# A patch stage that splits only the query and key weights, with the other weights split between gram heads

**Profile.** The page is one execution under the profiler, slowest core; times in us unless marked ns, Lnnn a source line. Parts: engine busy times, 40 slices in busy tenths (PEclk is TensorE's granted clock), DMA queues, the critical chain, the costliest instruction groups (busy, mean ns, idle before and its releaser), DMA issues. The chain is left out here.

```text
span 1341.0 us, 24901 instructions
## 1 busy us (share of the span) xinstructions
PE 994.2 (74%) x8476; PEld 717.0 (53%) x8477; DVE 809.1 (60%) x2046; ACT 560.1 (42%) x1016; POOL 511.6 (38%) x363
## 2 busy tenths in 40 slices
PE   3766999787878998898551199999901549999970
PEld 2764665444656777778541056666601526666650
DVE  2885238887467887744478834444458764444436
ACT  2434888565555454663267433333301113333320
POOL 4442043723665433231157624444305014444420
PEclk9897999898899898999855599999965569999995
DMA  6330132031201000100055211111141101111117
GB/s 212 113 124 1 25 82 66 21 102 30 74 11 31 11 11 1 31 11 1 22 168 182 92 44 55 55 55 55 51 130 37 54 21 55 55 56 57 56 48 202
DMA packets 69809, 84.09 MB, mean 63 GB/s; under 512 B 47584, under 2 KB 52384, under 8 KB 69216
## 3 DMA queue, kind: packets, MB, share of 16 engines
q1 hardware_dynamic: 58016, 47.87, 12.5%
q0 software_dynamic: 8256, 22.56, 5.4%
q10 hardware_dynamic: 3456, 12.58, 3.1%
HBM read 56.45 MB, written 26.53 MB: 62 GB/s over the span
## 5 line engine op out<-in xcount | busy, mean ns | idle before, releaser
L1154 POOL DMA_INDIRECT y_d<-e_ys,e_target x86 | 84.9, 987 | 235.3 <-DVE e_ys L1479 235.3
L1339 ACT ACTIVATE e_gt_h<-ps 128x512 f16<-128x512 f32 x86 | 51.3, 597 | 227.7 <-PE ps L1242 227.7
L1232 PE MATMUL ps<-experts_hi,e_xt_h 128*128 x344 | 132.5, 385 | 0.7 <-ACT e_xt_h L1330 0.4
L1232 PE MATMUL ps<-experts_hi,e_xt_l 128*128 x344 | 132.5, 385 | 0.0
L1232 PE MATMUL ps<-experts_lo,e_xt_h 128*128 x344 | 132.3, 385 | 0.0
L1467 DVE SCALAR_TENSOR_TENSOR e_raw<-ps,e_raw 128x512 f32<-128x512 f32 x86 | 59.5, 691 | 110.2 <-PE ps L1232 110.2
L1145 POOL DMA_INDIRECT e_raw<-zn_d,e_token x86 | 84.2, 979 | 82.4 <-DVE e_target L1446 56.8
L1471 DVE TENSOR_TENSOR e_gt_l<-ps,e_gt_h 128x512 f16<-128x512 f32 x86 | 59.5, 691 | 66.5 <-ACT e_gt_h L1339 66.5
L1252 PE MATMUL ps<-experts_hi,e_gt_h 128*128 x344 | 93.8, 273 | 3.1 <-DVE e_gt_l L1471 3.1
L1252 PE MATMUL ps<-experts_hi,e_gt_l 128*128 x344 | 93.8, 273 | 0.0
L1252 PE MATMUL ps<-experts_lo,e_gt_h 128*128 x344 | 93.8, 273 | 0.0
(11 more groups left out here) (243 smaller groups left out, 3142.2 us busy)
## 6 DMA issues: line engine op xcount, KB each, us to landing
e_raw<-experts_dram ACTq DMA_DIRECT2D x24, 512.0 KB, 3.9
e_wide<-y_d SPq DMA_DIRECT2D x16, 576.0 KB, 4.6
t_xin<-x_dram SPq DMA_DIRECT2D x8, 864.0 KB, 6.0
t_piece<-wall_dram SPq DMA_DIRECT2D x8, 768.0 KB, 4.4
gram_d<-g_gsb SPq DMA_DIRECT2D x128, 40.5 KB
g_gram<-gram_d SPq DMA_DIRECT2D x4, 1296.0 KB, 5.9
zn_d<-e_wide SPq DMA_DIRECT2D x16, 288.0 KB, 2.7
w_d<-g_w_out SPq DMA_DIRECT2D x4, 648.0 KB, 3.0
```

The costliest lines, as they stand in the source:

```text
L1154: nc.gpsimd.indirect_dma_start(m.y_d, bass.IndirectOffsetOnAxis(ap=target[:, q:q + 1], axis=0), ys[q % 2][:], None).then_inc(scattered[q % ...
L1232: last = nc.tensor.matmul(m.ps[:, 2 * p + c, :], x, w[:, bass.ds(e * (KD * FE) + k * FE, FE)], start=(n == 0), stop=(n == 3 * KD - 1))
L1339: nc.scalar.activation(gt_h[:], m.ps[:, GT, :], ACT.Copy).then_inc(gt_hi, 1)
```

**Starting point.**

| what | value |
|---|---|
| median of 3 runs (range) | 1340.39 us (1338.73 to 1343.82) |
| profiled execution: own time, span | 1343.02 us, 1341.0 us |
| busy share PE, DVE, ACT, POOL | 74%, 60%, 42%, 38% |
| first projection matmul | 23.34 us |
| first matmul of the gram stage | 122.3 us |

**Reference program.**

```python
patches = patchify(images, 16)                                   # 64 x 36 x 768
h = jnp.einsum('bnd,ed->bne', patches, W_proj) + b_proj + pos_emb
x = layernorm(h)
n = layernorm(x, ln1_w, ln1_b)
q, k = l2norm(silu(n @ Wq)), l2norm(silu(n @ Wk))                # 8 heads of 128
v, beta, alpha = silu(n @ Wv), sigmoid(n @ Wb), sigmoid(n @ Wa)
x = x + gdn_recurrence(q, k, v, alpha, beta) @ Wo
x = x + gelu(layernorm(x, ln2_w, ln2_b) @ W1 + b1) @ W2 + b2
h = h + x
z = layernorm(h)                                                 # then twice:
z = z + sum over the top 2 of 8 experts of gate * swiglu(rmsnorm(z))
h = h + z
```

**Change tried.** The first block is merged into the patch stage: the projection weights and the first two units are loaded first, the constants behind them. Per unit, only one eighth of the query and key weights (512 columns rather than 1536) is split. The other four matrices come in 16 pieces of 512 columns during the gram stage, loaded by ScalarE's queue into the space of `w_out` and split by ScalarE and VectorE between the heads; the clearing of `w_out` follows them. GpSimd makes each unit's lower half in two parts, the second behind the normalisation; VectorE makes that of unit 0. The plain norm's statistics are kept, and the norm itself is computed in the gram stage, a tile per head. TensorE takes the projection's products with the upper half first.

```diff
@@ patch stage, SyncE
+            sp.dma_start(p_stage[:], m.wp_in).then_inc(p_loaded, 16)
+            bring_x(0)
+            bring_x(1)
+            for dst, src in m.plain[:2]:
+                sp.dma_start(dst, src).then_inc(pos_loaded, 16)
...
+            bring_w(0)
+            bring_w(1)
...
+            for u in range(2, UNITS):
+                bring_x(u)
+                bring_w(u)
@@ patch stage, GpSimd
+            def lower(u, half):
+                if half == 0:
+                    pool.wait_ge(x_hi, u + 1)
+                part = slice(None), slice(KX * half, KX * half + KX)
+                nc.gpsimd.tensor_tensor(xl[u % 2][part], xin[u % 2][part], xh[u % 2][part], ALU.subtract).then_inc(x_lo, 1)
...
+            lower(1, 0)
+            lower(1, 1)
             for u in range(UNITS):
-                pool.wait_ge(var_ready, ONE + u + 1)
-                nc.gpsimd.tensor_tensor(m.rstd[0:TT, :], m.vareps[0:TT, :], m.minus_half[0:TT, 0:2 * TPU], ALU.pow).then_inc(root_ready, 1)
                 if u + 2 < UNITS:
-                    split_x(u + 2)
+                    lower(u + 2, 0)
+                pool.wait_ge(var_ready, u + 1)
+                nc.gpsimd.tensor_tensor(m.rstd[0:TT, TPU:2 * TPU], m.vareps[0:TT, TPU:2 * TPU], m.minus_half[0:TT, 0:TPU],
+                                        ALU.pow).then_inc(root_ready, 1)
+                if u + 2 < UNITS:
+                    pool.wait_ge(n_ready, u + 1)
+                    lower(u + 2, 1)
+                nc.gpsimd.tensor_tensor(m.first_root[0:TT, u, :], m.vareps[0:TT, 0:TPU], m.minus_half[0:TT, 0:TPU], ALU.pow).then_inc(root_ready, 1)
@@ patch stage, VectorE, norms(u)
                 if u >= 1:
                     split_nt(u - 1)
-                dve.wait_ge(root_ready, ONE + u + 1)
+                if u + 1 < UNITS:
+                    weights(u + 1)
+                dve.wait_ge(root_ready, 2 * u + 1)
...
                 ins.then_inc(n_ready, 1)
-                for j in range(TPU):
-                    nc.vector.scalar_tensor_tensor(nv(j), hv(j), m.mv[:, j, 0:1], m.rstd[:, j:j + 1].to_broadcast([TT, D]),
-                                                   ALU.subtract, ALU.mult)
@@ gram stage
+        REST_SLOTS = {1 + i * 3 // 2: i for i in range(REST_PIECES)}
+        N_SLOT = 2
...
+            def bring(i):
+                if i >= 2:
+                    act.wait_ge(r_lo, ONE + i - 1)
+                act.dma_start(r_stage[i % 2], m.rest_in[i]).then_inc(r_loaded[i % 2], 16)
+
+            def rest(i):
+                act.wait_ge(r_loaded[i % 2], 16 * (i // 2 + 1))
+                at_col = REST0 + i * RP
+                nc.scalar.activation(m.wall_hi[:, at_col:at_col + RP], r_stage[i % 2], ACT.Copy, scale=WS).then_inc(r_hi, 1)
+                if 1 <= i < REST_PIECES - 1:
+                    bring(i + 1)
...
                 for h in range(H):
+                    if u * H + h in REST_SLOTS:
+                        rest(REST_SLOTS[u * H + h])
                     if h + 2 < H:
                         head(u, h + 2)
...
                     low(b, slot)
+                    n = b * SLOTS + slot
+                    if n in REST_SLOTS:
+                        rest(REST_SLOTS[n])
+                    if N_SLOT <= n < N_SLOT + TILES:
+                        plain_norm((n - N_SLOT) // TPU, (n - N_SLOT) % TPU)
```

More of the change, by code:

```diff
@@ L39 @@
 WALL = 6 * WCOLS
+RP = 512
+QK_PIECES, REST_PIECES = 2 * WCOLS // RP, 4 * WCOLS // RP
 QS = 256.0
 ONE = 1
-DMA_SEMAPHORES = ("gathered", "scattered", "back", "stored", "out_stored", "small_stored", "w_stored", "w_loaded", "x_loaded", "loaded")
+DMA_SEMAPHORES = ("gathered", "scattered", "back", "stored", "out_stored", "small_stored", "w_stored", "w_loaded", "x_loaded", "loaded", "r_loaded")
 SEMAPHORES = {
     "grams": """qk_ready qk_act qk_hi qk_lo sq_ready sq_used gram_ready gram_taken logits_ready gates_taken norms_taken
-        sums inv masks cleared order built solved mixed w_free stored0 stored1 small_stored loaded w_stored""".split(),
+        sums inv masks cleared order built solved mixed w_free stored0 stored1 small_stored loaded w_stored
+        r_hi r_lo r_loaded0 r_loaded1""".split(),
     "tokens": """x_loaded0 x_loaded1 x_hi x_lo tok_ready tok_taken var_ready root_ready n_ready nt_ready nt_scaled nt_hi nt_lo
@@ L53 @@
         a_ready a_act a_hi a_lo y_ready y_taken order var_ready root_ready made""".split(),
-    "weights": "hi_done lo_done consts made loaded0 loaded1".split(),
+    "weights": "p_loaded p_hi p_lo s_loaded s_hi pos_loaded consts made x0_lo".split(),
 }
@@ L93, in passes @@
     return [(hi_a, hi_b), (lo_a, hi_b), (hi_a, lo_b)]
[L96 to L156, removed]
@@ L192, in phase_tokens @@
          order, w_hi, w_lo, *w_loaded) = m.sems["tokens"]
+        p_loaded, p_hi, p_lo, s_loaded, s_hi, pos_loaded, consts, made, x0_lo = m.sems["weights"]
         x_loaded = [x_loaded0, x_loaded1]
@@ L197, in phase_tokens @@
         nts = [sb(f"nts{p}", [128, KD, UT], F32) for p in range(2)]
-        piece = [sb(f"piece{p}", [128, WALL // UNITS], F32) for p in range(2)]
+        piece = [sb(f"piece{p}", [128, RP], F32) for p in range(2)]
+        p_stage = sb("p_stage", [128, KP * D], F32)
+        small = [(m.wba_in, m.wba_hi, m.wba_lo, sb("ba_stage", [128, KD * 2 * H], F32)),
+                 (m.router_in, m.router_hi, m.router_lo, sb("router_stage", [128, KD * E], F32))]
         tok_ps = [m.ps[0:TT, 2 * p:2 * p + 2, :].rearrange("p b n -> p (b n)")[:, 0:TPU * D] for p in range(2)]
         nt_ps = [m.ps[:, 4 + 2 * p:6 + 2 * p, 0:UT] for p in range(2)]
+        KX = KP // 2
         LINKS = 2
@@ L205, in _, with bring_x, bring_w @@
         def _(sp):
-            for u in range(UNITS):
+            def bring_x(u):
                 if u >= 2:
-                    sp.wait_ge(x_hi, ONE + u - 1)
-                    sp.wait_ge(x_lo, ONE + u - 1)
+                    sp.wait_ge(x_hi, u - 1)
+                    if u == 2:
+                        sp.wait_ge(x0_lo, 2)
+                    else:
+                        sp.wait_ge(x_lo, 2 * u - 4)
                 sp.dma_start(xin[u % 2][:], m.x[u]).then_inc(x_loaded[u % 2], 16)
+            def bring_w(u):
                 if u >= 2:
-                    sp.wait_ge(w_lo, ONE + u - 1)
-                sp.dma_start(piece[u % 2][:], m.wall[u]).then_inc(w_loaded[u % 2], 16)
+                    sp.wait_ge(w_lo, u - 1)
+                sp.dma_start(piece[u % 2][:], m.wqk_in[u]).then_inc(w_loaded[u % 2], 16)
+            sp.dma_start(p_stage[:], m.wp_in).then_inc(p_loaded, 16)
[3 more added lines that the diff above has]
+                sp.dma_start(dst, src).then_inc(pos_loaded, 16)
+            for src, _, _, stage in small:
+                sp.dma_start(stage[:], src).then_inc(s_loaded, 16)
+            for dst, src in m.plain[2:]:
+                sp.dma_start(dst, src).then_inc(consts, 16)
+            bring_w(0)
+            bring_w(1)
+            for phase in ("grams", "mix", "moe"):
+                for name, s in zip(SEMAPHORES[phase], m.sems[phase]):
+                    if not name.startswith(DMA_SEMAPHORES):
+                        sp.sem_inc(s, ONE)
+            for u in range(2, UNITS):
+                bring_x(u)
+                bring_w(u)
+            sp.wait_ge(consts, 16 * (len(m.plain) - 2))
         @block.scalar
@@ L219, in split_x @@
                 if u >= 2:
-                    act.wait_ge(tok_ready, ONE + u - 1)
+                    act.wait_ge(tok_ready, u - 1)
                 nc.scalar.activation(xh[u % 2][:], xin[u % 2][:], ACT.Copy).then_inc(x_hi, 1)
@@ L224, in weights @@
                 act.wait_ge(w_loaded[u % 2], 16 * (u // 2 + 1))
-                nc.scalar.activation(m.wall_hi[:, u, :], piece[u % 2][:], ACT.Copy, scale=WS).then_inc(w_hi, 1)
+                nc.scalar.activation(m.wall_hi[:, u * RP:(u + 1) * RP], piece[u % 2][:], ACT.Copy, scale=WS).then_inc(w_hi, 1)
             def split_nt(u):
-                act.wait_ge(nt_ready, ONE + u + 1)
+                if u == 0:
+                    act.wait_ge(consts, 16 * (len(m.plain) - 2))
+                act.wait_ge(nt_ready, u + 1)
                 if u >= 2:
-                    act.wait_ge(nt_lo, ONE + u - 1)
+                    act.wait_ge(nt_lo, u - 1)
                 for k in range(KD):
@@ L234, in split_nt @@
                 last.then_inc(nt_scaled, 1)
-                act.wait_ge(nt_scaled, ONE + u + 1)
+                act.wait_ge(nt_scaled, u + 1)
                 nc.scalar.activation(m.nt_hi[:, u, :, :], nts[u % 2][:], ACT.Copy).then_inc(nt_hi, 1)
+            act.wait_ge(p_loaded, 16)
+            nc.scalar.activation(m.wp_hi[:], p_stage[:], ACT.Copy, scale=WS).then_inc(p_hi, 1)
             split_x(0)
             split_x(1)
+            act.wait_ge(s_loaded, 16 * len(small))
+            for _, hi, _, stage in small:
+                nc.scalar.activation(hi[:], stage[:], ACT.Copy, scale=WS).then_inc(s_hi, 1)
+            weights(0)
```

(144 more changed lines are left out.)

**Outcome.** New time over old: 0.9739, so faster.

The changed kernel takes 1305.42 us (median of 4 runs, 1302.14 to 1307.31) against 1340.88 us before: a ratio of 0.9739, 95% interval 0.972 to 0.9757, or 35.5 us less. The profiled executions have spans of 1305.6 and 1341.0 us.

What follows compares the result with a forecast made beforehand. VectorE's turn, held up by GpSimd, was taken to pace the patch stage, with TensorE the next bound. Savings of 27 us there and 13 at the start, less 5 in the gram stage, gave 35 us: 1305 us, 8 in 10 between 1294 and 1319.

Steps and rivals of the forecast that it cites:

- The start: Kernel start: one block and small constant loads leave the way of the first patches; first matmul near 10 us, 13 us saved.
- VectorE, not TensorE, paced the turn of 11.8 us: Patch stage, up to 122 us: VectorE's turn per unit sets the pace, while TensorE waits 29.0 us for normalised tokens.
- GpSimd's lower half held it up: Patch stage: the three normalising operations take 4.46 us when GpSimd's 3.44 us lower half starts with them, 1.27 us without.
- The savings in a turn: Patch stage, per turn: lower half's place 3.2 us, smaller weight split 1.2 us, plain norm 1.26 us, leaving some 6.1 us.
- its two terms: Patch stage, per turn: the work moved out, 1.2 us for the smaller weight split and 1.26 us for the plain norm.
- TensorE becomes the bound at about 7 us: Patch stage: TensorE needs about 7 us a unit at full clock, more than VectorE's 6.1 us; 7.5 us taken.
- the collision that remains: Patch stage: remaining lower halves still meet VectorE's two-operand work, so 7.5 us a turn was taken rather than about 7.
- the patch stage saves 27 us: Patch stage: six long turns and two of 8.6 us become eight of 7.5 us, about 27 us saved.
- The pieces in the gram stage cost 5 us: Gram stage: 16 weight pieces, each half a microsecond of ScalarE plus a DMA issue; slack takes most, about 5 us shows.
- 1.2 us a turn for them: Patch stage: the weight split shrinks from 1.75 us to a third, saving 1.2 us a turn.
- The slower case (1368 us): Gram stage: pieces stall the pipeline, TensorE falls to low clock, three 21 us units take twice as long; slower 0.02.

**Why the prediction was right in its sum and wrong in two of its steps.**

The cause of the 35.5 us: the first projection matmul comes at 9.0 us instead of 23.3 (14.3 us), and a unit's turn in the patch stage (the time from one unit to the next on VectorE) is 7.88 us instead of 11.79 (26.6 us over the stage). The turn is shorter because the plain norm has left it and GpSimd's lower half runs in two parts, in stretches where VectorE then has little that it can hold up. The two belong together: with the plain norm alone put back the kernel took 16.5 us longer, with only the lower half back ahead of the normalisation 9.3 us. About 5.5 us are given back in the stages behind.

- **The start, 13 us forecast, 14.3 measured.** Right. With semaphores and constants issued ahead of the first patches again, the first matmul came at 16.9 us and the kernel took 1316.2 us, so the order of the issues is 7.9 us of it. The rest was not run by itself; by the traces it is an earlier issue of the patches (3.05 us) and the first lower half, for which TensorE no longer waits (3.45 us).
- **VectorE, not TensorE, paced the turn of 11.8 us, and GpSimd's lower half held it up.** Right. TensorE waited 29.0 us for normalised tokens before the change and 12.3 us after it. With only the lower half put back ahead of the normalisation, the kernel took 1314.7 us and its steady turns were 8.8 to 9.7 us long, with one of VectorE's operations held for over 4 us in each.
- **The savings in a turn were added up: 3.2 us for the lower half's place, 1.2 for the smaller weight split, 1.26 for the plain norm.** This step failed; they are not independent. With the plain norm and all weights back in the patch stage and only the lower half in its new place, the stage took 99.5 us against 99.0 before: nothing gained. A turn was 11.73 us, against 11.79. The plain norm follows the normalisation, so it stood beside the lower half in turn, at 4.40 us instead of 1.26. With the plain norm alone put back the kernel took 1321.9 us and a turn 10.67 us. With the work moved and the lower half in its old place, four steady turns were 9.39 us in the mean: the moved work takes 2.4 us from a turn in the old place, as its two terms had it, and the new place then takes another 1.5 us and not 3.2. It pays because the plain norm has left it.
- **TensorE becomes the bound at about 7 us, and 7.5 us was taken.** The step failed, though the number is near. The turn of 7.88 us is GpSimd's: two parts of a lower half, two roots and the wait for the normalisation, a chain that the forecast did not add up. With the second part left out for six units, three steady turns were 6.40 to 7.35 us, 6.72 in the mean, with TensorE busy nearly throughout, so TensorE needs about the 7 us worked out for it. The term that was mis-sized is the collision that remains, for which the forecast allowed 0.5 us. The variance line takes 1.71 us instead of 0.16 beside the first part of the lower half, which costs GpSimd's chain only a wait of 0.17 us, as GpSimd is at work meanwhile; but VectorE's own lower halves then come beside the root, which takes 1.89 us instead of 0.85. Without these 1.2 us the chain would be about 6.7 us long (an estimate: 7.88 less 0.17 and 1.04).
- **That the patch stage saves 27 us was partly luck.** Its own terms (six turns of 11.8 and two of 8.6, less eight of 7.5) give 28 us. The steady turns then came out 0.4 us longer than 7.5, and the last two, in which GpSimd has one part of a lower half or none, shorter, at 6.33 and 5.81 us, so that 26.6 us came out.
- **The pieces in the gram stage cost 5 us.** Right in size: 3.4 us in that stage and 2.0 in the next. TensorE, without a gap in the first 72 us of the gram stage before, has gaps of 2.97 us there now. Single stages differ by up to 4.9 us between kernels with the same work in them, so the two are better taken together: the five kernels with the pieces there take 541.6 to 546.4 us for both stages, the three without them 535.8 to 539.2 us.
- **What that says of the weights.** I had counted 1.2 us a turn for them as a gain. With the weights alone back in the patch stage the kernel took 1305.9 us against 1305.4: of the 7.9 us that moving them saved in the patch stage, 5.8 are paid in the gram stage and the one behind it, and the rest does not show in the time.
- **The slower case (1368 us), in which the pieces starve TensorE until its clock falls, did not come.** In the three windows of 24 us that hold the pieces TensorE's granted clock was 0.95, 1.00 and 1.00; in the same three before it was 0.91, 1.00 and 1.00.

The Trainium skill, SBUF — State Buffer, section Who interferes with whom, says that a VectorE instruction with two SBUF inputs contends with a GpSimd instruction that reads SBUF, that `tensor_scalar` can contend too, and that whichever issues first makes the other wait for all of it. The traces agree. Behind a lower half that ended at 52.01 us (50.19 + 1.82) the variance line ended at 52.04. The statistics line, with one input, kept its 0.42 us beside the lower half. And where VectorE's lower half had begun first, it was GpSimd's root that grew, from 0.85 to 1.89 us.

**What to carry to other kernels.**

When a long operation of GpSimd stalls VectorE, moving it does not free the time by itself: see which two-operand work stands at the new place, and take that away first. Add up savings in a turn only when no two of them share a stretch, and work out the turn of every engine in the loop, the helper's queue included, before naming the next bound. Work that is moved into a stage where TensorE has no idle time is paid for there (here 5.8 us of the 7.9 that the weights saved): ask for its price on both sides.

**What the hardware showed that was not expected.**

- A VectorE operation on 3 elements a partition can cost 1.71 us: the variance line (L329) alone is 0.16 us, and was held by GpSimd's lower half for nearly all of the 1.82 us that this took.
- The stall works both ways. GpSimd's root over 3 columns is 0.85 us alone, 1.29 us when a split of VectorE of 0.75 us has begun ahead of it, 1.89 us when a weight split of 0.67 us follows that one, and 2.96 us when the weight split takes 1.74 us. Over 6 columns the root is 1.36 us alone and was 3.43 us beside the latter.
- The first operation of a turn on VectorE, which adds one SBUF operand to one from PSUM (L314), kept its 0.94 to 0.95 us while GpSimd's lower half ran; in the last unit, without one, it was 0.95 us.
